# Two of four batches share the first stage of a fused block: a second set of buffers and new turns between the stages

**Trace summary.** How to read it: one execution, slowest core, us unless ns; L and a number is a source line. 1 busy time by engine, 2 the same in 40 slices (tenths; PEclk the granted TensorE clock), 3 DMA queues, 4 the chain that set the end, 5 groups by cost and what they waited for, 6 DMA issues and landing times.

```text
span 1271.3 us, 16311 instructions
## 1 busy us (share of the span) xinstructions
PE 1119.8 (88%) x6418; PEld 668.9 (53%) x6436; DVE 802.2 (63%) x1411; ACT 585.6 (46%) x873; POOL 165.0 (13%) x163
## 2 busy tenths in 40 slices
PE   3558769989888786999999998999999999999994
PEld 2335445446444342454444444777877777785441
DVE  5676887987988854332351222777667677764765
ACT  3744744884868653430120212555555555552210
POOL 0000000000000000000047700000000000000775
PEclk8688889999999888999999998999999999999997
DMA  9240140117005107660025543999999999994777
GB/s 325 82 165 1 34 149 1 50 41 273 18 1 159 57 34 190 184 289 1 1 112 207 208 106 114 264 311 292 297 324 301 288 281 286 264 255 145 219 224 214
DMA packets 181388, 215.03 MB, mean 169 GB/s; under 512 B 90816, under 2 KB 126272, under 8 KB 180800
## 3 DMA queue, kind: packets, MB, share of 16 engines
q1 hardware_dynamic: 171072, 180.43, 47.2%
q0 software_dynamic: 10240, 33.56, 8.1%
HBM read 125.62 MB, written 67.37 MB: 152 GB/s over the span
## 4 chain that ended last, share of the span: by engine, by line
PE 51%; DVE 3%; DMA 2%; POOL 1%; ACT 1%; issue 1%; DVEq 0%; POOLq 0%
PE banks L1355 20%; PE banks L1311 14%; PE banks L1367 10%; PE banks L1334 7%; DMA rows_mem<-expert_rows,small_u 2%; DVE X L1911 1%; POOL rows_mem L676 1%; PE banks L1292 0%; DVE arena L1842 0%; DVEq L1913 0%; DVE arena L1845 0%; DVE arena L1874 0%; ACT arena L955 0%; ACT X L922 0%; DVE arena L1721 0%
## 5 line engine op out<-in xcount | busy, mean ns | idle before, releaser
L1355 PE MATMUL banks<-rows_mem,arena 128*128 128x256 f16 (+1 forms) x2304 | 259.4, 274 | 6.5 <-DVE arena L1874 5.6
L1355 PEld LDWEIGHTS banks<-rows_mem,arena 128*128 128x128 f16 (+1 forms) x2304 | 235.5, 107 | 32.9 <-issue 7.2
L1311 PE MATMUL banks<-rowsT_mem,arena 128*128 128x512 f16 x924 | 205.7, 383 | 8.4 <-DVE arena L1739 6.4
L1311 PEld LDWEIGHTS banks<-rowsT_mem,arena 128*128 128x128 f16 x924 | 91.0, 99 | 120.7 <-DVE arena L1739 7.3
L676 POOL DMA_INDIRECT rows_mem<-expert_rows,small_u x64 | 71.3, 1113 | 462.6 <-DMA expert_rows<-arena 443.4
L1367 PE MATMUL banks<-arena 128*128 128x512 f16 (+1 forms) x576 | 129.7, 379 | 0.4 <-DVE arena L1894 0.4
L1334 PE MATMUL banks<-arena 128*128 128x512 f16 x528 | 114.8, 379 | 1.1 <-DVE arena L1845 1.1
L952 ACT ACTIVATE arena<-banks 128x512 f32<-128x512 f32 x44 | 26.2, 596 | 181.0 <-PE banks L1311 181.0
L1842 DVE SCALAR_TENSOR_TENSOR arena<-banks,arena 128x512 f32<-128x512 f32 x44 | 30.4, 691 | 97.5 <-ACT arena L952 96.5
L1367 PEld LDWEIGHTS banks<-arena 128*128 128x128 f16 (+1 forms) x576 | 56.2, 98 | 61.9 <-issue 0.8
L984 ACT ACTIVATE arena<-banks 128x256 f32<-128x256 f32 (+1 forms) x96 | 36.8, 383 | 108.4 <-PE banks L1355 106.4
(11 more groups left out here) (200 smaller groups left out, 1554.9 us busy)
## 6 DMA issues: line engine op xcount, KB each, us to landing
dispatched_rows<-arena SPq DMA_DIRECT2D x4, 4096.0 KB, 14.6
expert_rows<-arena SPq DMA_DIRECT2D x32, 512.0 KB, 5.7
rows_mem<-in_L_ffn_w_gate_dram SPq DMA_DIRECT2D x16, 704.0 KB, 6.0
rows_mem<-in_L_ffn_w_up_dram SPq DMA_DIRECT2D x16, 704.0 KB, 7.4
arena<-in_L_ffn_w_gate_dram SPq DMA_DIRECT2D x16, 704.0 KB, 5.7
arena<-in_L_ffn_w_up_dram SPq DMA_DIRECT2D x16, 704.0 KB, 7.3
shared_pairs<-arena SPq DMA_DIRECT2D x3, 2816.0 KB, 23.9
rows_mem<-in_L_ffn_w_down_dram SPq DMA_DIRECT2D x16, 512.0 KB, 4.6
```

The costliest lines, as they stand in the source:

```text
L1311: last = pe.matmul(bank[gate_bank(b, c) + w], wt[:, wp, j, c * P:(c + 1) * P], XRT[:, b, xp, j, :], start=(n == 0 and j == 0), stop=(n == ...
L1355: last = pe.matmul(bank[2 + c][0:fn, w * CAP:(w + 1) * CAP], wt[:, wp, j, f0:f0 + fn], erT[s][:, xp, j, :], start=(n == 0 and j == 0), sto ...
```

**Old kernel.**

- time, median of 3 runs: 1271.63 us (1268.59 to 1272.83)
- profiled execution: its time, its span: 1273.11 us, 1271.3 us
- busy share PE, DVE, ACT, POOL: 88%, 63%, 46%, 13%
- PE matmuls, weight loads: 1119.8 us x6418, 668.9 us x6436
- mean granted TensorE clock: 0.943 of full speed
- HBM read, written: 125.62 MB, 67.37 MB

**Reference program.**

```python
# x: [4, 512, 512]; four sublayers, each added to x
x = x + tanh(g_xattn[0]) * L0_xattn(layernorm(x), fside, ctx)   # stage a
x = x + tanh(g_ffn[0])   * L0_ffn(layernorm(x), w_up, w_down)   # stage b
x = x + tanh(g_xattn[1]) * L1_xattn(layernorm(x), ctx, Wq, bq, Wk, bk)  # stage c
x = x + tanh(g_ffn[1])   * L1_ffn(layernorm(x), ...)            # stage r, then experts

def smooth_quant_linear(x, w):          # stage a, twice for each batch
    amax_x, amax_w = max(abs(x), axis=0), max(abs(w), axis=0)
    s = sqrt(max(amax_x, EPS) / max(amax_w, EPS))
    xs, ws = x / s, w * s
    x_scale, w_scale = rowmax(abs(xs)) / 127, rowmax(abs(ws)) / 127
    return round(xs / x_scale) @ round(ws / w_scale).T * x_scale * w_scale.T

def L0_xattn(x, gate_up, down):         # gate_up = fside[b], down = ctx[b]
    gate, up = split(smooth_quant_linear(x, gate_up))
    return smooth_quant_linear(silu(gate) * up, down)

# L0_ffn: Hadamard transform, int8 rows, ternary weights
#   (weight_quant: w / mean(abs(w)) rounded to -1, 0, 1), relu squared, the same again
# L1_xattn: attention of ctx with itself, mixes the rows of x
# L1_ffn: RMS norm, top 4 of 32 experts with a capacity of 256, and a shared expert
```

**Change tried.** Batches 0 and 1 go through stage a together: `in_step` takes one batch up to the end of a segment, then the other. Batch 1 has buffers of its own (`rows_mem` and a part of `arena`), small columns of its own, and the banks 6 and 7. Batches 2 and 3 follow one at a time in set 0. The semaphores are shared, and `nth` turns a batch's own count into the place in the common order. x, fside and ctx of batch 1 are loaded ahead of the ternary weights, under one new semaphore. The raw ternary weights lie in `rowsT_mem` and their scratch in `arena`; stage b's first normed rows wait for all four ternary quarters, and stage c's first load waits until both batches have left stage a. The turns of all engines are new. The ring of gather buffers has 11 places in place of 12. The engines' work itself (the instructions and their shapes) stays.

```diff
 TURNS = {
     "PE": (
-        "a12 t1 a15 c2 a1 c4 a4 c2 a2 c1 a1 c1 a4 b2 a2 b4 a2 b1 a1 b2 a1 b1 a2 b2 a2 b4 a5 b1 a2 b1 a4 b1 a2 b2 a2 "
...
+        "a22 t1 a54 b6 c1 b2 a2 b2 a2 c1 b1 a1 b1 a1 c1 a1 b2 a1 c2 b2 a2 b3 c1 b7 a1 b1 a1 b1 c1 a2 c1 b3 a2 c2 a5 "
...
-        "b1 a3 c1 r1 b1 r1 b1 c3 a2 c1 a3 b3 s1 b1 s1 c1 s1 c1 s2 b2 s1 c1 s1 b2 s1 b2 s2 c1 b1 s1 r1 s1 b1 s1 b3 r1 "
-        "s1 r1 c2 r1 b11 s1 b1 s1 r1 b1 r1 b1 c1 r1 c3 r1 b1 r1 c1 b1 c1 r2 b1 r1 b3 c4 s2 c1 s1 c1 s3 c1 s2 c1 s1 "
...
+        "a40 t1 s1 t2 a1 t1 a2 t1 a3 t1 a11 t1 a7 t2 a6 b3 a2 b1 a3 b2 a1 b1 a1 b4 a5 b4 a6 c1 a2 b11 c1 b1 a1 b1 c1 "
...
+        "s1 r9"
     ),
     "POOL": (
...
+SEGMENT = True
+GROUPS = ((0, 1), (2,), (3,))
+
+
+def in_step(batches):
+
+    while batches:
+        for batch in tuple(batches):
+            for at_end in batch:
+                yield
+                if at_end:
+                    break
+            else:
+                batches.remove(batch)
+
+
+def nth(b, i, *ends):
+
+
+    if b > 1 or i == 0:
+        return ends[-1] * b + i
+    first = max([0] + [e for e in ends if e < i])
+    last = min(e for e in ends if e >= i)
+    return 2 * first + b * (last - first) + i - first
+
+
+def before(b):
+
+    return b - 1 if b == 3 else b - 2
...
-NGR = 12
+NGR = 11
...
-        maxs = scal(8)
...
+        maxs = [scal(8) for k in range(2)]
...
-        fs_buf = part(0, 2048).rearrange("p (t c) -> p t c", t=TPB)
-        cx_buf = part(2048, 1024).rearrange("p (t c) -> p t c", t=TPB)
...
-        wupR = rows_mem[:, 0:DC * IB]
-        wdownR = rows_mem[:, DC * IB:DC * IB + IBC * D]
-        scrB = rowsT_mem[:, 0:DC * IB]
+        a_mem = [lambda at, n: arena[:, at:at + n],
+                 lambda at, n: rows_mem[:, at:at + n] if at < 7680 else arena[:, at + 15872:at + 15872 + n]]
+        fs_buf = [mem(0, 2048).rearrange("p (t c) -> p t c", t=TPB) for mem in a_mem]
+        cx_buf = [mem(2048, 1024).rearrange("p (t c) -> p t c", t=TPB) for mem in a_mem]
...
+        def set_of(b):
+            return 1 if b == 1 else 0
+
+        def bankA(b, i):
+            return bank[6 + i] if b == 1 else bank[i]
+
+        wupR = rowsT_mem[:, 0:DC * IB]
+        wdownR = rowsT_mem[:, DC * IB:DC * IB + IBC * D]
+        scrB = part(15872, DC * IB)
...
+            def load_x(first, last, signal):
+                sp.dma_start(X[:, TPB * D * first:TPB * D * last].rearrange("p (n c) -> p n c", c=D),
+                             x[first:last].rearrange("b (t p) c -> p (b t) c", p=P)).then_inc(signal, 16)
+
+            load_fside(0, a_fside_in)
+            load_ctx(0, a_ctx_in)
+            load_x(1, 2, second_in)
+            load_fside(1, second_in)
+            load_ctx(1, second_in)
...
+                for b in range(2, BATCH):
+                    sp.wait_ge(q_intT, nth(before(b), 8, 8, 12))
+                    load_fside(b, a_fside_in)
+                    yield
+                    sp.wait_ge(q_intT, nth(before(b), 12, 8, 12))
...
+                    if b == 2:
                         sp.wait_ge(zeroed, 1)
+                        clear_rows(1)
                     clear_rows(b)
...
-                sp.wait_ge(wb_ready, 4)
...
                 for b in range(BATCH):
+                    if b == 0:
+                        sp.wait_ge(a_used, 2)
                     wait(sp, c_proj, 2 * b)
...
             def stage_b():
                 for b in range(BATCH):
                     act.wait_ge(b_nb, b + 1)
+                    if b == 0:
+                        act.wait_ge(wb_ready, 4)
...
-                    last = pe.transpose(bank[n % 2][:, t * P:(t + 1) * P], src[:, t, j * P:(j + 1) * P], ident)
+                    last = pe.transpose(bankA(b, n % 2)[:, t * P:(t + 1) * P], src[:, t, j * P:(j + 1) * P], ident)
...
+            def stage_a_batch(b):
+                k = set_of(b)
+                if b == 1:
+                    pe.wait_ge(second_in, 48)
+                else:
+                    pe.wait_ge(a_fside_in, 16 * max(b, 1))
+                if b > 1:
+                    pe.wait_ge(a_out, nth(before(b), TPB, TPB))
+                for n in range(DC):
+                    if n >= 2:
+                        pe.wait_ge(a_max, nth(b, n - 1, 4, 8, 10, 12))
+                    column(b, n, fs_buf[k], n)
+                    yield n == DC - 1
+                pe.wait_ge(a_xn, nth(b, TPB, TPB))
+                for n in range(DC, 2 * DC):
+                    pe.wait_ge(a_max, nth(b, n - 1, 4, 8, 10, 12))
+                    column(b, n, xnA[k], n - DC)
+                    yield n == 2 * DC - 1
+                if b != 1:
+                    pe.wait_ge(a_ctx_in, 16 * max(b, 1))
...
+                for group in GROUPS:
+                    yield from in_step([stage_a_batch(b) for b in group])
...
-                pe.matmul(bank[7][:, 0:2], ones, wsum, start=True, stop=True).then_inc(wb_tot, 1)
+                pe.matmul(bank[5][:, 0:2], ones, wsum, start=True, stop=True).then_inc(wb_tot, 1)
                 yield
 
...
                 pe.wait_ge(had_in, 16)
+                pe.wait_ge(wb_scale, 1)
                 for b in range(BATCH):
...
+            def stage_a_batch(b):
+                k = set_of(b)
+                stat = "aA"[k]
+                if b == 1:
+                    dve.wait_ge(second_in, 48)
+                if b == 2:
+                    dve.wait_ge(x_in, 16)
+                for t in range(0, TPB, 2):
+                    stats(stat, b, t)
+                    stats(stat, b, t + 1)
+                    yield
+                moments(stat, a_var)
+                yield SEGMENT
+                for n in range(2):
+                    column_max(b, n, maxs[k][:, 4 + n:5 + n])
+                    yield
```

More of the change, by code:

```diff
@@ L297, in flamingo_block @@
         tg = scal(4)
[L298 to L302, removed]
+        bn = {s: scal(6 * TPB) for s in "aAbcr"}
+        mv = {s: scal(2 * TPB) for s in "aAbcr"}
+        veps = {s: scal(TPB) for s in "aAbcr"}
+        rstd = {s: scal(TPB) for s in "aAbcr"}
+        nb = {s: scal(TPB) for s in "aAbcr"}
         ms = scal(TPB)
@@ L306, in flamingo_block @@
         xbias = scal(TPB)
-        maxs = scal(8)
[L308 to L318, removed]
+        maxs = [scal(8) for k in range(2)]
+        cmax = [scal(2) for k in range(2)]
+        lim = [scal(8) for k in range(2)]
+        inv_lim = [scal(4) for k in range(2)]
+        ratio = [scal(4) for k in range(2)]
+        root = [scal(4) for k in range(2)]
+        s_col = [scal(4) for k in range(2)]
+        rs_col = [scal(4) for k in range(2)]
+        rowmax = [scal(8) for k in range(2)]
+        rowscale = [scal(8) for k in range(2)]
+        rowinv = [scal(8) for k in range(2)]
+        gscale = [scal(4) for k in range(2)]
         wsum = scal(2)
@@ L354, in var_of @@
             return pairs(mv[s])[:, :, 1]
[L357 to L367 removed]
+        a_mem = [lambda at, n: arena[:, at:at + n],
+                 lambda at, n: rows_mem[:, at:at + n] if at < 7680 else arena[:, at + 15872:at + 15872 + n]]
+        fs_buf = [mem(0, 2048).rearrange("p (t c) -> p t c", t=TPB) for mem in a_mem]
+        cx_buf = [mem(2048, 1024).rearrange("p (t c) -> p t c", t=TPB) for mem in a_mem]
+        xnA = [mem(3072, 2048).rearrange("p (t c) -> p t c", t=TPB) for mem in a_mem]
+        hA = [mem(5120, 2048).rearrange("p (t c) -> p t c", t=TPB) for mem in a_mem]
+        wbcA = [mem(7168, 512) for mem in a_mem]
+        intsT = [mem(7680, 2048).bitcast(BF16).rearrange("p (j t) -> p j t", j=DC) for mem in a_mem]
+        actA = [mem(9728, 1024).rearrange("p (t c) -> p t c", t=TPB) for mem in a_mem]
+        def set_of(b):
[5 more added lines that the diff above has]
+        scrB = part(15872, DC * IB)
         wupQ = part(10752, 2048).bitcast(BF16).rearrange("p (j o) -> p j o", j=DC)
@@ L625, in _, with roots_a_batch @@
             pool.wait_ge(halves_ready, 2)
-            def roots_a():
[L628 to L635, removed]
+            def roots_a_batch(b):
+                k = set_of(b)
+                stat = "aA"[k]
+                pool.wait_ge(a_var, nth(b, 1, 1))
+                pool.tensor_tensor(rstd[stat], veps[stat], mhalf4, ALU.pow).then_inc(a_root, 1)
+                yield SEGMENT
+                for r, n in enumerate((DC, CC)):
+                    pool.wait_ge(q_ratio, nth(b, r + 1, 1, 2))
+                    pool.tensor_tensor(root[k][:, 0:n], ratio[k][:, 0:n], phalf[:, 0:n], ALU.pow).then_inc(q_root, 1)
+                    yield SEGMENT
+            def roots_a():
+                for group in GROUPS:
+                    yield from in_step([roots_a_batch(b) for b in group])
             def roots_b():
@@ L702, in ternary, with magic_rows @@
                         yield
-            def magic_rows(rows, col):
-                act.activation(rows, rows, ACT.Identity, bias=magic, scale=rowinv[:, col:col + 1]).then_inc(q_magic, 1)
+            def magic_rows(k, rows, col):
```

(245 more changed lines are left out.)

271 lines of the change are left out of this document (19 added, 252 removed), and 28 rows, old and new, of the table TURNS.

**Outcome.** Change in run time: +0.46%.

| | before | changed |
|---|---|---|
| time, median of 6 runs | 1272.4 us (1268.59 to 1276.18) | 1278.88 us (1275.94 to 1280.57) |
| profiled execution: its time, its span | 1273.11, 1271.3 us | 1275.94, 1274.1 us |
| mean granted TensorE clock | 0.943 | 0.947 |

The changed kernel is slower: the ratio is 1.0046, with a 95% interval of 1.0027 to 1.0065, so about 6 us. Its profiled execution is the fastest of its six; read the differences in time from the medians and the places from the trace.

A forecast was written before the change was run, and what follows sets the result against it. Dependent chains bound the kernel before 200 us, PE and DVE work after; a second chain takes out some 9 us of DVE work early, most stays, about 8 us off 1271.6: 1264 us, between 1246 and 1281.

The forecast's parts named there:

- both end near 107 us: Stage a of batches 0 and 1: 76 us of DVE work from 12 us, plus waits, ends both near 107 us.
- a few us: DVE's third step, early in stage a: a wait for batch 1's loads, a few us behind batch 0's.
- About as much idle time of PE is taken out: By 107 us: some 9 us of DVE work, and about as much idle time of PE, is taken out.
- Most of the gain should stay: Behind the early stretch: work bounds the time there, so most of the gain stays, about 8 us off 1271.6.
- The denser TensorE and its clock: Early stretch with two chains: the denser PE may be granted more clock; no size given.
- The way to the other side: Stage c's steps and late stage b pile up behind both chains; last batch reaches the router later: 1280 us.
- The ring of 11: Last gathers: the gather ring with 11 places may cost 1 us.

**Why the prediction was wrong.**

It said 1264 us, 8 us faster; the time is 1278.9 us against 1272.4 us, about 6 us slower.

**The main cause.** Going in step by whole segments hides too little. The two batches leave the first stage together at 128.6 us, not at 107 us as the prediction had it, and in the changed order what stands behind them in the engines' fixed strings takes 380.6 us more to the last update of the attention stage. That update ends at 509.2 us in the changed kernel and at 503.7 us before, and this 5.5 us is the loss: from there to the end all seven traces take 765 to 770 us. Had the pair left at 107 us with the same distance, the update would have ended near 488 us, by estimate. With one segment end taken out on the vector engine the pair left 2.0 us earlier and that update came 3.9 us earlier. With batch 1 behind batch 0 the pair left 26.9 us later, that update came 31.7 us later, and the kernel took 31.5 us more (1310.4 us). In these two kernels the distance from the pair to the update was 378.7 and 385.4 us. The smaller shift is read from one trace each, and its 2.4 us in time are within the noise.

**The step that failed: "both end near 107 us".** The sum took the vector engine's work, 76 us, a start at 12 us, and some 19 us of waits, for which it gave no source. The trace has a start at 11.4 us, 82.8 us of work of the two batches and the ternary weights, 3.6 us of other stages' work in between, and 31 us idle. So of the 21.6 us missed, 12 us are waits that were put too low, 7 us work that was put too low, and 4 us other stages' work that had no term, less 1 us for the earlier start. Four waits make 24 us of the idle time: 7.1 us for batch 1's loads, 9.0 us for batch 0's first matmul behind batch 1's transposes, 5.6 us for the same in the second half, 2.5 us for a ternary step on the scalar engine. The prediction named only the first, at "a few us". The price of work on one engine says nothing of a chain that goes round three: while the vector engine does a segment of both batches the scalar engine waits (8.2 and 12.3 us), and then the other way round. The overlap is there, but it is 26.9 us of a lone batch's 65.1 us.

**"About as much idle time of PE is taken out" failed too.** Up to 128.6 us TensorE's idle time rose from 57.2 to 62.5 us (128.6 less 71.4, and less 66.1 us of busy time). The vector engine's lead at that point is 4.3 us, not 9 us. The kernel before was no lone chain in that time: it had batch 0's attention steps, batch 0's second stage and a part of batch 1's first stage to fill its waits.

**"Most of the gain should stay"** holds in the changed order and worked against the forecast: with the pair 26.9 us later the last update came 31.7 us later, so nothing behind it took the delay up. But an equal lead against the kernel before did not stay: 4.3 us more of the vector engine's work done at 128.6 us went with an update 5.5 us later, since the order behind the pair is another one. The reason given, that the stretch from 200 us on is bound by work, was tested by no run. For the stretch before it, between 136 and 202 us, TensorE's work does not bound the time in this order: with batch 0's attention steps cut there from 10.8 to 3.2 us of TensorE, the last update came 0.3 us earlier, and the kernel took 1277.3 us (ratio 1.0050 against 1.0046).

**The denser TensorE and its clock.** In the first 50 us the granted clock rose from 0.75 to 0.96, but from 50 to 100 us it fell from 0.77 to 0.64; between 50 and 75 us, where each group of four transposes waits for the scalar engine, it was 0.50. The mean up to 128.6 us went from 0.79 to 0.76, so the hoped-for gain had the wrong sign in the stretch that the change makes denser. Behind it, up to the last update, the clock rose from 0.92 to 0.94.

**The way to the other side** that the prediction named, attention steps that pile up until the last batch is late, named the direction and the size (1280 us); as far as the runs show, it is not the cause. They do stand later: 14 of TensorE's attention steps follow the last step of the second stage, against 8 before. But with the old order put back behind the pair, and 8 steps there again, the kernel took 1300.6 us, as the vector engine had 29 us less to do between 128.6 and 250 us. And the attention steps moved out of the first 100 us show no cost where they stand now. The run with the old order changed more than this lag, so a share of the lag in the loss is not excluded.

**The ring of 11** shows no loss: from the last update of the attention stage to the end the two kernels with 12 places took 767.6 and 766.5 us, the five with 11 places 764.9 to 769.7 us. A cost of 1 us, as predicted, would not be seen in this spread, and no run put the ring of 12 back alone.

**What stays open.** The distance of 380.6 us belongs to the order that was written; with the old order it was 405.2 us. Whether a third order behind the same pair would be 6 us shorter and so make up the loss, and whether shorter segments would bring the pair nearer to 107 us, was not tried.

**What to carry to other kernels.**

When two chains are laid side by side on engines with fixed strings, take the time from the chain that goes round the engines, segment by segment, and not from the busiest engine's work: a segment that covers both batches on one engine is a wait for the other engines. Compare with what filled the gaps before, since work moved forward also leaves a hole where it was. And once the strings are fixed, measure how a shift early in them reaches the end; here 26.9 us became 31.7 us, while 7.6 us of matmuls left out off the chain brought nothing.

**What the runs showed of the hardware.**

Work taken off TensorE went with a lower granted clock in the stretch where it was taken. With batch 0's attention steps cut down, TensorE was busy 57.7 us in place of 61.7 between 128.6 and 202 us, and its clock there was 0.88 in place of 0.93 (0.92 in a third kernel that has these steps whole and one segment end less on the vector engine); between 180 and 190 us, behind a stretch with more gaps, it was 0.86 in place of 1.00. The 64 matmuls of the second stage's second rotation in that stretch took 435 ns each in place of 402 ns, 2.1 us in all. In the kernel before, the same cut went with 0.71 in place of 0.76 up to 105 us. Each of these is one trace against one trace. The clock has two levels, 1.2 and 2.4 GHz; these shares are means over the two. The Trainium skill says in "TensorE: Matmul & The Clock Gate", Part 1, that the gate sets the level by how busy the array has been; the lower clocks beside the lower busy times agree with that.
